# The half-filled last chunk of the second layer: its low-order part moved to partitions 64 to 127

### Which function is being tuned?

```python
base_up = xt @ w_up.T            # w_up, w_gate: 704 x 256
base_gate = xt @ w_gate.T
for e in range(8):
    c = jnp.sum(jnp.where(sf == e, wf, 0.0), axis=1)
    lo_up = 2.0 * (xt @ up_A[e].T @ up_B[e].T)
    lo_gate = 2.0 * (xt @ gate_A[e].T @ gate_B[e].T)
    h_e = jax.nn.silu(base_up + lo_up) * (base_gate + lo_gate)
    ch = c[:, None] * h_e
    mixed_h = mixed_h + ch
    lora_down = lora_down + 2.0 * (ch @ down_A[e].T @ down_B[e].T)
out = mixed_h @ w_down.T + lora_down
```

### Which lines change?

For the last chunk alone, POOL writes the low part to partitions 64 to 127 of the tile whose partitions 0 to 63 hold the high part. The adapter's and the down weights of that chunk are laid twice, once for each half of the partitions. One product with the low part of the weights and one with their high part then take the place of three. (The product of the two low parts is added by this, which the three left out.) POOL waits for its own previous subtraction before, and for this one after; two of the three clearings at the start go. The tile `ml` has one chunk less.

```diff
@@ -1442,7 +1442,7 @@
         s = m.sb("s", [P, 2, 2, G])
         ch, cl = m.sb("ch", [P, 2, G], F32R), m.sb("cl", [P, 2, G], F32R)
         mx = m.sb("mx", [P, 2, G])
-        mh, ml = m.sb("mh", [P, C1, G], F32R), m.sb("ml", [P, C1, G], F32R)
+        mh, ml = m.sb("mh", [P, C1, G], F32R), m.sb("ml", [P, C1 - 1, G], F32R)
         ta = [head.xam, m.sb("ta1", [P, G])]
         th, tl = xah, xal
         yo = m.sb("yo", [P, SUB, D])
@@ -1594,11 +1594,15 @@
                     pe.wait_ge((c_lo, mix_lo)[i], chunk(t, c))
                     if c == 0:
                         reach(pe, t_masked, 2 * t)
-                    if c == C1 - 1 and isinstance(t, int) and t == 0:
-                        pe.wait_ge(rest_zero, 3)
-                    part = (ch[:, c % 2, :], cl[:, c % 2, :]) if i == 0 else (mh[:, c, :], ml[:, c, :])
-                    mm3(pe, pa[:, i, :], w(W1_BLK + c * BLK1 + 2 * D + 2 * P), part,
-                        c == 0, c == C1 - 1).then_inc((a0_done, a1_done)[i], 1)
+                    weights = w(W1_BLK + c * BLK1 + 2 * D + 2 * P)
+                    if c == C1 - 1:
+                        both = ch[:, c % 2, :] if i == 0 else mh[:, c, :]
+                        pe.matmul(pa[:, i, :], weights[1], both, start=False, stop=False, skip_group_check=True)
+                        last = pe.matmul(pa[:, i, :], weights[0], both, start=False, stop=True, skip_group_check=True)
+                    else:
+                        part = (ch[:, c % 2, :], cl[:, c % 2, :]) if i == 0 else (mh[:, c, :], ml[:, c, :])
+                        last = mm3(pe, pa[:, i, :], weights, part, c == 0, False)
+                    last.then_inc((a0_done, a1_done)[i], 1)
 
                 def out(b):
                     return pf[:, b // 2, (b % 2) * D:(b % 2 + 1) * D]
@@ -1611,9 +1615,15 @@
                     pe.wait_ge(mix_lo, chunk(t, c))
                     if c == 0 and more:
                         pe.wait_ge(spread_copied, copied_at(t + 1, (4, 3)[o]))
+                    weights = w(W1_BLK + c * BLK1 + 2 * D + 3 * P, D)
                     for b in (2 * o, 2 * o + 1):
-                        last = mm3(pe, out(b), (tokens(mh[:, c, :], b), tokens(ml[:, c, :], b)),
-                                   w(W1_BLK + c * BLK1 + 2 * D + 3 * P, D), c == 0 and b % 2 == 0, False)
+                        if c == C1 - 1:
+                            both = tokens(mh[:, c, :], b)
+                            pe.matmul(out(b), both, weights[1], start=False, stop=False, skip_group_check=True)
+                            last = pe.matmul(out(b), both, weights[0], start=False, stop=False, skip_group_check=True)
+                        else:
+                            last = mm3(pe, out(b), (tokens(mh[:, c, :], b), tokens(ml[:, c, :], b)), weights,
+                                       c == 0 and b % 2 == 0, False)
                     if o == 1:
                         last.then_inc(down_done, 1)
 
@@ -1705,7 +1715,7 @@
                 def take_turned(g):
                     act.wait_ge(turned_done, g + 1)
                     if isinstance(g, int) and g == 0:
-                        act.wait_ge(rest_zero, 3)
+                        act.wait_ge(rest_zero, 1)
                     nc.scalar.copy(cT[0:NC1, :], turned).then_inc(turned_copied, 1)
 
                 def take_spread(g, i, q):
@@ -1943,8 +1953,7 @@
                     if more:
                         head.route_part(V, g, MASKS1, CUT1)
 
-                for part in (cT[:, :], mh[HALF:P, C1 - 1, :], ml[HALF:P, C1 - 1, :]):
-                    V.memset(part.bitcast(F32), 0.0).then_inc(rest_zero, 1)
+                V.memset(cT[:, :].bitcast(F32), 0.0).then_inc(rest_zero, 1)
                 over_groups_ahead(dve, body)
 
             @block.gpsimd
@@ -1954,11 +1963,21 @@
 
                 def split_c(t, c):
                     pool.wait_ge(c_hi, chunk(t, c))
-                    sub(cl[r(c), c % 2, :], s[r(c), c % 2, 0, :], ch[r(c), c % 2, :], c_lo)
+                    to = ch[HALF:P, c % 2, :] if c == C1 - 1 else cl[:, c % 2, :]
+                    if c == C1 - 1:
+                        pool.wait_ge(c_lo, chunk(t, c - 1))
+                    sub(to, s[r(c), c % 2, 0, :], ch[r(c), c % 2, :], c_lo)
+                    if c == C1 - 1:
+                        pool.wait_ge(c_lo, chunk(t, c))
 
                 def split_mix(t, c):
                     pool.wait_ge(mix_hi, chunk(t, c))
-                    sub(ml[r(c), c, :], mx[r(c), c % 2, :], mh[r(c), c, :], mix_lo)
+                    to = mh[HALF:P, c, :] if c == C1 - 1 else ml[:, c, :]
+                    if c == C1 - 1:
+                        pool.wait_ge(mix_lo, chunk(t, c - 1))
+                    sub(to, mx[r(c), c % 2, :], mh[r(c), c, :], mix_lo)
+                    if c == C1 - 1:
+                        pool.wait_ge(mix_lo, chunk(t, c))
 
                 def body(t, q, prev, this, more, ahead):
                     u = t - 1
@@ -2089,7 +2108,7 @@
         else:
             a, n = slice(c * P, H1), np.zeros((P, HALF), np.float32)
             parts += [_rows(np.concatenate([up[:, a], gate[:, a]], axis=1)), np.zeros((P, D), np.float32),
-                      ub[:, a], n, n, gb[:, a], da[b], wd[b]]
+                      ub[:, a], n, n, gb[:, a], np.concatenate([da[a], da[a]]), np.concatenate([wd[a], wd[a]])]
     parts += [_b_rows(v["L1_ffn_down_B"].transpose(0, 2, 1))]
     return _cols(parts, W1_PAD)
```

### Where does the old version spend its time?

One profiled execution on the slowest core, in us unless ns is written; L12 is line 12 of the kernel. 1 busy time (PEld: TensorE's weight loads), 2 busy tenths in 40 slices (PEclk: granted clock), 3 DMA queues, 4 the chain that ended last, 5 costly groups with the idle time before them and its releaser, 6 DMA issues. The chain is left out here.

```text
span 1215.2 us, 17746 instructions
## 1 busy us (share of the span) xinstructions
PE 1143.1 (94%) x5842; PEld 950.5 (78%) x5842; DVE 700.6 (58%) x1547; ACT 441.7 (36%) x874; POOL 435.3 (36%) x436
## 2 busy tenths in 40 slices
PE   5999999999999998389999879999999999999997
PEld 4877778787878786289998757878788888888876
DVE  4336353635363635566675656767676768675753
ACT  3332232232323231144453435344434344453421
POOL 0222232313131322086775434344434344432232
PEclk9999999999999999589999989999999999999999
DMA  5010101010110000165555321121212121201010
GB/s 214 1 32 23 46 9 48 5 48 10 43 31 22 14 23 5 37 188 149 153 164 144 96 72 48 35 70 35 71 35 69 35 69 31 74 18 35 1 35 18
DMA packets 52493, 68.56 MB, mean 56 GB/s; under 512 B 5840, under 2 KB 44496, under 8 KB 52432
## 3 DMA queue, kind: packets, MB, share of 16 engines
q1 hardware_dynamic: 45904, 49.94, 13.0%
q0 software_dynamic: 6528, 17.83, 5.6%
HBM read 45.74 MB, written 22.02 MB: 56 GB/s over the span
## 5 line engine op out<-in xcount | busy, mean ns | idle before, releaser
L825 POOL TENSOR_TENSOR p_hl<-p_s,p_hh 128x512 fp32r<-128x512 f32 x64 | 84.1, 1315 | 352.0 <-ACT p_hh L584 352.0
L675 DVE TENSOR_TENSOR p_s<-p_s,p_pair 128x512 f32<-128x512 f32 x64 | 44.0, 687 | 150.8 <-ACT p_s L579 149.7
L1953 POOL TENSOR_TENSOR p_cl<-p_s,p_ch 128x512 fp32r<-128x512 f32 (+1 forms) x48 | 67.9, 1416 | 159.7 <-ACT p_ch L1728 159.7
L579 ACT ACTIVATE p_s<-p_pair 128x512 f32<-128x512 f32 x64 | 38.3, 599 | 233.7 <-PE p_pair L107 233.7
L1826 DVE TENSOR_TENSOR p_s<-p_s,p_pair 128x512 f32<-128x512 f32 (+1 forms) x96 | 65.3, 685 | 87.1 <-ACT p_s L1723 84.0
L1953 POOL TENSOR_TENSOR p_ml<-p_mx,p_mh 128x512 fp32r<-128x512 f32 (+1 forms) x48 | 66.1, 1380 | 101.1 <-ACT p_mh L1733 101.0
L105 PE MATMUL p_pair<-w_xl,w_wh 128*128 128x512 f32 x256 | 102.2, 399 | 0.0
L106 PE MATMUL p_pair<-w_xh,w_wl 128*128 128x512 f32 x256 | 101.3, 396 | 0.0
L107 PE MATMUL p_pair<-w_xh,w_wh 128*128 128x512 f32 x256 | 101.1, 395 | 0.0
L1403 POOL DMA_INDIRECT p_xg<-h,w_tile_tokens x72 | 71.5, 993 | 76.6 <-POOLq L376 36.3
L1723 ACT ACTIVATE p_s<-p_pair 128x512 f32<-128x512 f32 (+1 forms) x96 | 57.2, 596 | 99.6 <-PE p_pair L107 98.0
(11 more groups left out here) (350 smaller groups left out, 3284.2 us busy)
## 6 DMA issues: line engine op xcount, KB each, us to landing
y<-p_yb SPq DMA_DIRECT2D x72, 128.0 KB, 2.2
p_stage<-w SPq DMA_DIRECT2D x36, 121.5 KB, 2.8
w_xraw<-xT SPq DMA_DIRECT2D x8, 512.0 KB, 3.8
h<-p_rows SPq DMA_DIRECT2D x8, 512.0 KB, 3.2
w_h_xc<-x SPq DMA_DIRECT2D x8, 512.0 KB, 4.7
x<-w_h_xc SPq DMA_DIRECT2D x8, 512.0 KB, 3.0
p_yo<-x SPq DMA_DIRECT2D x8, 512.0 KB, 3.9
out<-p_yo SPq DMA_DIRECT2D x8, 512.0 KB, 2.9
```

Of the source, the lines that this page charges most:

```text
L579: nc.scalar.activation(s[:, c % 2, :], pair[c % 2][0][:, :], ACT.Silu).then_inc(s_done, 1)
L675: nc.vector.tensor_tensor(s[:, c % 2, :], s[:, c % 2, :], pair[c % 2][1][:, :], ALU.mult).then_inc(h_done, 1)
L825: nc.gpsimd.tensor_tensor(hl[:, c % RING, :], s[:, c % 2, :], hh[:, c % RING, :], ALU.subtract).then_inc(h_lo, 1)
L1953: nc.gpsimd.tensor_tensor(out, a, b, ALU.subtract).then_inc(sem, 1)
```

### How fast was the old version?

| | |
|---|---|
| median of 3 runs | 1216.19 us (1214.58 to 1216.29) |
| the profiled execution's own time | 1217.12 us |
| its span in the profile | 1215.2 us |
| mean granted clock of PE | 0.977 |
| PE busy (matmul) | 1143.1 us, 94% |
| PE weight load busy | 950.5 us, 78% |
| DVE, ACT, POOL busy | 700.6, 441.7, 435.3 us |
| matmuls | 5,842 |

### Faster or slower?

New time over old: 0.9946, so faster.

| | before | after |
|---|---|---|
| median | 1215.61 us (6 runs, 1213.95 to 1216.36) | 1208.78 us (6 runs, 1207.24 to 1209.88) |
| ratio | | 0.9946, 95% interval 0.9934 to 0.9957 |
| span of the profiled execution | 1215.2 us | 1206.9 us |
| matmuls | 5,842 | 5,794 |

The kernel became faster by 6.8 us by the medians; by the ratio it is 0.54%, between 5.2 and 8.0 us. The median of before here is over all its runs, three of which were made after the value quoted ahead of the prediction.

The account below looks back on a forecast made before the run. The prediction took TensorE to bound the kernel. Savings of 7.5 us over 8 groups and 0.2 us in the last, less 0.5 us, gave 1216.2 - 7.7 + 0.5, about 1209.0 us, between 1206.5 and 1212.5 us.

Parts of the forecast that it names:

- TensorE bounds the kernel, and products removed shorten it one for one: Second layer: TensorE is busy without a gap except in the last group, so removed products shorten the span nearly one for one.
- A matmul costs the 0.23 or 0.12 us to the next start, not the 0.40 or 0.28 us of its row: Last chunk of each group: 2 x 0.23 + 4 x 0.12 = 0.94 us saved, 7.5 us over 8 groups.
- The half-empty chunk costs as much as a full one: Last chunk: its removed products counted at 0.23 and 0.12 us each; the prediction did not state this assumption.
- The last group saves its share of 0.94 us, and 0.2 us more by the low clock, and 0.5 us are lost: Last group: 0.2 us extra from one adapter product at 0.43 us; 0.5 us off for it and small waits.
- GpSimd's output across partitions, and its waits for its own results, fit into the slack: GpSimd, last chunk: same subtractions written to other partitions, plus a drain, fit in 1.86 us of slack.
- few tenths: GpSimd, last chunk: guessed length in us of a drain, waiting for its own result; no row had one.
- the slack quoted: Last chunk: low part ready at 835.01 us, used by TensorE at 836.87, so 1.86 us to spare.
- the prediction's way to the other side: GpSimd subtraction takes twice 1.29 us, later chunks slip too: 11 us lost, about 1219.5 us; chance of slower overall 0.04.

### Why was the prediction right, but for the last group?

Main cause: the change takes 48 matmuls off TensorE, which in the second layer, but for the last group, has no gap to fill, and the time falls by their price (0.23 us for one of 512 columns, 0.12 us for one of 256, from its start to the next start) and by nothing else that can be measured. With only these 48 products put back, and the new layout, the new waits of GpSimd and the dropped clearings kept, the kernel took 1215.52 us against 1215.61 before and 1208.78 after; the interval of this comparison leaves about 1 us either way for all the rest.

- **TensorE bounds the kernel, and products removed shorten it one for one.** Right. In both kernels TensorE is busy 70.0 of 70 us at the full granted clock from 840 to 910 us, and the period of a group fell from 62.55 to 61.62 us. The full busy time alone doesn't prove it, as waits under 0.2 us hide in it; the price does. With one product left in place of two the period fell by 0.78 us more, 84% of the price, with TensorE as busy: the bound is still TensorE, but waits of 0.1 to 0.2 us a group begin to show in the distances between starts.
- **A matmul costs the 0.23 or 0.12 us to the next start, not the 0.40 or 0.28 us of its row.** Right, and the step on which most hangs: by the rows' lengths (2 x 0.40 + 4 x 0.28 = 1.92 us a group) the forecast gain would have been 15 us. 0.94 us a group were forecast, 0.93 measured in the profiles; with the four down products alone put back a group grew by 0.47 us, which is 4 x 0.117. The Trainium skill, page TensorE: Matmul & The Clock Gate, section Back-to-back issue gap, also says that sustained throughput goes by this gap, and gives for an isolated product at the full clock columns over 2.4 plus 2.5 ns, 216 ns for 512 columns, and at the half clock columns over 1.2, which makes an estimate of 427 ns. The trace has 0.233 us, 8% more, and 0.43 us. Its figure for a long stream with weight loads, about 131 ns for 512 columns, is not what this trace shows, and the 0.233 us decide. By the first of the page's figures the 48 products would be an estimate of 6.9 us.
- **The half-empty chunk costs as much as a full one.** This stood behind the count, unsaid, and held. Before the change the products of the last chunk, whose operands were half zeros, took the same 0.23 and 0.12 us as those of the full ones. The same page of the Trainium skill (section Why this matters for your kernels) says that a product over 32 rows takes as long as one over 128; all products here run over 128, so no run shows it. What the change lives on is shown: the 64 rows that held zeros carry the low part at the same 0.23 and 0.12 us a product.
- **The last group saves its share of 0.94 us, and 0.2 us more by the low clock, and 0.5 us are lost.** Mis-sized: the last group took 47.2 us before and 47.7 and 47.1 us in two profiles of after, so it gained between -0.5 and 0.1 us, not 0.6. The step had two things wrong. First, a product ahead of the pause saves nothing there. TensorE's wait for a low part of the fifth chunk ended 34.0 us after the start of the group in before and in after, and was 2.41 us long before and 2.65 after: one adapter product's 0.23 us went into it. Second, the length of the stretch at half the granted clock behind the pause, where each product costs nearly double, was taken over from the one profile of before: it was 3.4 us in before, and 6.8 and 3.4 us in the two profiles of after. In the second of these TensorE also waited 0.45 us for the very last low part. Products that nobody uses, put into the pause, kept the clock at full and the last group at 45.6 us; the median of that kernel, 1209.15 us, doesn't show the gain. Seven groups at 0.93 us are 6.5 us, and the measured gain is 6.8 us, with an interval of 5.2 to 8.0: the times alone could not have told whether the last group pays. The forecast gain was 7.2 us; that 1209.0 us lies only 0.2 us from the measured time is in part luck, as the 1216.2 us it started from lay 0.6 us above the median of all runs of before.
- **GpSimd's output across partitions, and its waits for its own results, fit into the slack.** The forecast of no cost was right: the subtraction took 1.29 us either way. The guessed "few tenths" of a wait for its own result were 0.45 us where the trace shows them: GpSimd's next instruction after the subtraction of the mix, which followed at once before, started that much after its end, four times. Between two subtractions it was 0.07 us. Neither cost TensorE anything that the comparison with the products put back (ratio 1.0001, 0.9992 to 1.0010) can show. But the slack quoted, 1.86 us, was that of the mix's low part; the tighter one, of the single expert, is 0.19 to 1.13 us at four of the six group boundaries after the first (0.29 to 1.13 us at the same four before), and in the last group both low parts come with 0.08 to 0.64 us to spare. Had the subtraction been twice as long, as the prediction's way to the other side had it, the kernel would have taken about 1216.9 us (measured with it done twice), a change of about nothing, and not 1219.5 us: each late low part costs about the time by which it is late, once, and does not spread.

### What carries over to other kernels?

On an engine that is never idle, price a removed instruction by the distance to the next start, and count only those stretches where the engine is full: in the group with a pause the same saving was worth nothing that could be measured, and what was saved ahead of the pause only made the pause longer. Where a value is kept in a high and a low part and a chunk fills only half of the partitions, the other half can hold the low part, and a product is saved for the price of a weight laid twice. Before the work of a helper engine is lengthened, look up the slack at every one of its hand-overs and in every group, not at one: here it went from 0.08 to 3.03 us.

### What did the runs show of the hardware that was not expected?

- A subtraction on GpSimd of 64x512 elements takes 1.29 us whether its output goes to the partitions of its inputs or to the other 64 (before, in place: 1.284 and 1.287 us; after: 1.291 and 1.289 us, means of 8), and hardly less than one of 128x512 (1.30 us median).
- The stretch at half the granted clock in the last group had different lengths in two executions of the same kernel, 6.8 and 3.4 us, with a pause of 2.65 and 2.64 us at the same place. In the profiles of four further kernels, before among them, it was 3.4 us, and in one 6.8 us. In one execution the clock fell 0.7 us before the pause had ended (after, 1187.9 us), in another 2.2 us behind its end (1193.5 us).
- A wait of GpSimd for its own last result took 0.45 us (between the subtraction's end at 831.76 us and the next instruction at 832.21 us), where without the wait the next one followed at once. Between a subtraction and a second one that waits for it, in the kernel with the subtraction doubled, it was 0.07 us (1196.45 to 1196.52 us).
- The same kernel reached its second layer at 705.0 us in one execution and at 706.7 us in another, so of the 2.3 us by which the traces of before and after differ there, nothing has to be explained by the change.
